# The last group of scores turned by TensorE with its values in two column halves, 26 batches' statistics aggregated by themselves, and fifteen unread matmuls

**Trace summary.** The page is one execution under the profiler, slowest core; times in us unless marked ns, Lnnn a source line. Parts: engine busy times, 40 slices in busy tenths (PEclk is TensorE's granted clock), DMA queues, the critical chain, the costliest instruction groups (busy, mean ns, idle before and its releaser), DMA issues.

```text
span 881.0 us, 14493 instructions
## 1 busy us (share of the span) xinstructions
PE 817.6 (93%) x3817; PEld 679.2 (77%) x3817; DVE 797.9 (91%) x962; ACT 713.0 (81%) x1040; POOL 690.3 (78%) x329
## 2 busy tenths in 40 slices
PE   1087999999999999999999999999999999999995
PEld 1065888888888888888888888888888787888883
DVE  5789999999999999999999999999999988999981
ACT  3578888898888888898888888988888878888861
POOL 0016888898888888888888888988888887888984
PEclk9999999999999999999999999999999999999998
DMA  9908799998989899988899989899998887899794
GB/s 365 407 4 203 192 229 234 241 234 230 229 222 244 231 229 237 240 231 221 235 230 235 227 235 241 230 227 235 236 230 227 233 227 194 243 237 225 199 233 132
DMA packets 80671, 201.17 MB, mean 228 GB/s; under 512 B 27365, under 2 KB 27882, under 8 KB 80618
## 3 DMA queue, kind: packets, MB, share of 16 engines
q1 hardware_dynamic: 43968, 132.17, 52.9%
q10 hardware_dynamic: 36650, 68.45, 33.1%
HBM read 48.50 MB, written 17.83 MB: 75 GB/s over the span
## 4 chain that ended last, share of the span: by engine, by line
PE 87%; DMA 4%; DVE 3%; ACT 2%; issue 1%; SPq 1%; ACTq 0%; DVEq 0%
PE value_sums L823 38%; PE scores L799 13%; PE scores L800 13%; PE scores L801 13%; PE projected L779 6%; DMA turned<-in_x 3%; PE projected L772 2%; PE projected L774 2%; PE projected L773 2%; SPq L262 1%; DMA pt_low<-turned 1%; DVE neg_max L628 1%; ACT probs L512 1%; DVE turned L640 1%; DVE stats L562 0%
## 5 line engine op out<-in xcount | busy, mean ns | idle before, releaser
L341 POOL TENSOR_TENSOR pt_low<-pt_low,pt_high 128x1024 fp32r<-128x1024 f32 x256 | 614.2, 2408 | 119.6 <-ACT pt_high L476 118.4
L476 ACT CAST pt_high<-pt_low 128x1024 fp32r<-128x1024 f32 x256 | 267.7, 1046 | 92.9 <-DMA pt_low<-turned 77.2
L628 DVE TENSOR_REDUCE neg_max<-scores 128x1 f32<-128x1024 f32 x256 | 309.2, 1208 | 24.6 <-PE scores L801 24.4
L640 DVE STREAM_TRANSPOSE turned<-probs 128x1024 f32<-128x1024 f32 x256 | 313.1, 1223 | 1.0 <-ACT probs L512 1.0
L512 ACT ACTIVATE probs<-scores,neg_max 128x1024 f32<-128x1024 f32 x256 | 285.2, 1114 | 33.6 <-DVE neg_max L628 33.3
L799 PE MATMUL scores<-u_high,y_high 128*128 128x512 f32 x512 | 206.7, 404 | 7.9 <-ACT probs L512 7.3
L800 PE MATMUL scores<-u_low,y_high 128*128 128x512 f32 x512 | 200.4, 391 | 0.0
L801 PE MATMUL scores<-u_high,y_low 128*128 128x512 f32 x512 | 200.1, 391 | 0.0
L823 PE MATMUL value_sums<-pt_high,v_high 128*128 128x512 f32 x512 | 138.7, 394 | 8.8 <-ACT pt_high L476 6.7
L823 PE MATMUL value_sums<-pt_high,v_low 128*128 128x512 f32 x512 | 136.9, 390 | 0.0
L823 PE MATMUL value_sums<-pt_low,v_high 128*128 128x512 f32 x512 | 136.5, 389 | 0.0
(11 more groups left out here) (95 smaller groups left out, 521.6 us busy)
## 6 DMA issues: line engine op xcount, KB each, us to landing
pt_low<-turned SPq DMA_DIRECT2D x640, 128.0 KB, 3.7
pt_low<-turned ACTq DMA_DIRECT2D x384, 128.0 KB, 3.8
x_in<-in_x SPq DMA_DIRECT2D x32, 512.0 KB, 5.5
inv_rows<-inverses ACTq DMA_DIRECT2D x64, 256.0 KB, 3.5
out_dram<-x_in SPq DMA_DIRECT2D x32, 512.0 KB, 3.9
turned<-in_x SPq DMA_DIRECT2D x28, 512.0 KB, 7.6
inverses<-inv_blocks ACTq DMA_DIRECT2D x64, 16.0 KB
w_in<-in_w_kqv ACTq DMA_DIRECT2D x1, 192.0 KB
```

The lines of the kernel that those rows point to most:

```text
L341: nc.gpsimd.tensor_tensor(slab(pt_low[:, slot, a]), raw_slab(slot, a), slab(pt_high[:, buf, a]).bitcast(F32), ALU.subtract).then_inc(pt_lo ...
L476: nc.scalar.copy(pt_high[:, buf, a].rearrange("p m i -> p (m i)"), raw_slab(slot, a)).then_inc(pt_high_ready, 1)
L628: nc.vector.tensor_reduce(neg_max[:, j % SMALL:j % SMALL + 1], scores[j % 2][:, :], axis=AX.X, op=ALU.max, negate=True).then_inc(max_ready, 1)
L640: nc.vector.transpose(turned[:, buf, :, :, t, :].rearrange("p q m i -> p m q i"), probs[:, j % PROBS, :].rearrange("p (m q j) -> p m q j", ...
```

**Old kernel.**

| what | before |
|---|---|
| time, median of 3 runs | 885.28 us |
| profiled execution, its own time | 882.88 us |
| span of its profile | 881.0 us |
| mean granted TensorE clock | 0.994 |
| TensorE busy | 817.6 us (93%) |
| VectorE busy | 797.9 us (91%) |
| ScalarE busy | 713.0 us (81%) |
| GpSimd busy | 690.3 us (78%) |
| chain that ended last | PE 87%, DMA 4%, DVE 3%, ACT 2% |
| one matmul of a score, 128x512 (L800) | 391 ns mean |

**Reference program.**

```python
# x: (32, 128, 32, 32) float32
mean = jnp.mean(x, axis=(0, 2, 3), keepdims=True)
var = jnp.var(x, axis=(0, 2, 3), keepdims=True)
t = (x - mean) * jax.lax.rsqrt(var + EPS)
t = t * gamma[None, :, None, None] + beta[None, :, None, None]
t = t.reshape(B, C, H * W).transpose(0, 2, 1)
kqv = t @ W_kqv.T + b_kqv
q, k, v = jnp.split(kqv, 3, axis=-1)
attn = jax.nn.softmax(jnp.einsum('bnc,bmc->bnm', q, k) / scale, axis=-1)
o = jnp.einsum('bnm,bmc->bnc', attn, v)
o = o @ W_proj.T + b_proj
o = o.transpose(0, 2, 1).reshape(B, C, H, W)
return o + x
```

**Change tried.** The last group of the last pair (four tiles) is no longer transposed by VectorE and moved by DMA. Its four exponentials stay in four buffers, TensorE transposes each in eight 128x128 blocks into banks of PSUM (two projection banks or a score bank), ScalarE takes the high part and VectorE the low part from there. Its value products are two sets of 24 matmuls with 256 columns, and outputs follow per set; the last batch's store is two transfers. VectorE inverts the last row sums at a step of its own, and the inverses go to a buffer of their own. The early aggregate covers 26 batches in place of 29 and stands after the first of VectorE's last five batches in place of the third. Fifteen unread matmuls run in place of twelve. Cut to its core:

```diff
-WARM_UP = 12
+WARM_UP = 15
-LATE_DVE, LATE_ACT = 2, 1
+LATE_DVE, LATE_ACT = 4, 2
+LAST_TILES, LAST_SLOT = (0, 1, 3, 2), (PAIRS * PAIR_GROUPS - 1) % RING
+LAST_TURNS, LAST_HIGHS, LAST_LOWS = {16: 0, 17: 1, 18: 3, 20: 2}, {17: 0, 18: 1, 19: 3, 21: 2}, {18: 0, 19: 1, 20: 3, 22: 2}
+LAST_SUMS, LAST_READ, LAST_VALUES = 16, 20, 24
...
+        last_rows = y_low[:, 0, 0:BANK].bitcast(F32)
+        last_probs = (probs[:, 0, :], probs[:, 1, :], u[:, 0, :], u[:, 1, :])
+        last_banks = (projections, scores[0], projections, scores[1])
+        last_sum_banks = (value_sums[last_buf], scores[0])
...
-            moves(PAIRS * PAIR_GROUPS - 1, 1, (PAIRS * PAIR_GROUPS - 1) % RING)
...
+            def last_high_part(n):
+                act.wait_ge(last_turned, LAST_TILES.index(n) + 1)
+                act.wait_ge(highs_used, PAIRS * PAIR_GROUPS - 2)
+                act.wait_ge(pt_low_ready, (PAIRS * PAIR_GROUPS - 2) * BLOCKS)
+                nc.scalar.copy(pt_high[:, last_buf, n].rearrange("p m i -> p (m i)"), last_banks[n][:, :]).then_inc(last_high, 1)
...
+                if last and j == LAST_SUMS:
+                    dve.wait_ge(exp_ready, PAIRS * PAIR)
+                    invert_sums(pair, PAIR - 1)
...
-                    if j <= PAIR:
+                    if j <= (PAIR - GROUP if last else PAIR):
                         turn_blocks(pair, j - 1)
...
+            def last_low_part(n):
+                dve.wait_ge(last_high, LAST_TILES.index(n) + 1)
+                nc.vector.tensor_tensor(pt_low[:, LAST_SLOT, n].rearrange("p m i -> p (m i)"), last_banks[n][:, :],
+                                        pt_high[:, last_buf, n].rearrange("p m i -> p (m i)").bitcast(F32),
+                                        ALU.subtract).then_inc(last_low, 1)
...
+            def last_turn(n):
+                pe.wait_ge(exp_ready, PAIRS * PAIR - GROUP + max(n, LAST_TILES[0]) + 1)
+                if n == 0:
+                    pe.wait_ge(proj_low, nth_chunk(BATCHES - 1, V1) + 1)
+                if n == 2:
+                    pe.wait_ge(last_low, 1)
+                for m in range(TILES):
+                    done = nc.tensor.transpose(last_banks[n][:, m * P:(m + 1) * P], last_probs[n][:, m * P:(m + 1) * P],
+                                               ident[:, :])
+                done.then_inc(last_turned, 1)
+
+            def last_values(half):
+                tiles = slice(half * (GROUP // HALVES), (half + 1) * (GROUP // HALVES))
+                sums = last_sum_banks[half][:, 0:BANK // HALVES]
+                pe.wait_ge(last_high, (half + 1) * (GROUP // HALVES))
+                pe.wait_ge(out_ready, PAIRS * PAIR_GROUPS - 2)
+                for n, (v, pt, t) in enumerate(VALUE_PRODUCTS):
+                    if n == LOW_FROM:
+                        pe.wait_ge(last_low, (half + 1) * (GROUP // HALVES))
+                    done = nc.tensor.matmul(sums, v[:, 1, t * CHANNELS:(t + 1) * CHANNELS],
+                                            pt[:, LAST_SLOT if pt is pt_low else last_buf, tiles, t, :],
+                                            start=(n == 0), stop=(n == len(VALUE_PRODUCTS) - 1))
+                done.then_inc(last_sums, 1)
...
+                    if j in LAST_TURNS:
+                        last_turn(LAST_TURNS[j])
...
+            for half in range(HALVES):
+                last_values(half)
```

More of the change, by code:

```diff
@@ L36 @@
 PREVIOUS_LOW = 0
+LAST_TILES, LAST_SLOT = (0, 1, 3, 2), (PAIRS * PAIR_GROUPS - 1) % RING
+LAST_TURNS, LAST_HIGHS, LAST_LOWS = {16: 0, 17: 1, 18: 3, 20: 2}, {17: 0, 18: 1, 19: 3, 21: 2}, {18: 0, 19: 1, 20: 3, 22: 2}
+LAST_SUMS, LAST_READ, LAST_VALUES = 16, 20, 24
+HALVES = 2
 SMALL = 8
-WARM_UP = 12
+WARM_UP = 15
 PROBS = 2
@@ L66, in lagged, with final, lagged_slab @@
     return (pair, g) if g >= 0 else (pair - 1, g + PAIR_GROUPS)
+def final(event):
+    return isinstance(event[0], int) and event == (PAIRS - 1, PAIR_GROUPS - 1)
+def lagged_slab(pair, j, lag):
+    event = lagged(pair, j, lag)
+    return None if event and final(event) else event
 def nth_chunk(batch, k):
@@ L153, in attention_program @@
         scores = [psum(f"scores{k}", [P, TOKENS]) for k in range(2)]
-        projected = [psum(f"projected{k}", [P, BANK]) for k in range(2)]
+        projections = psum("projected", [P, 2 * BANK])
+        projected = [projections[:, k * BANK:(k + 1) * BANK] for k in range(2)]
         value_sums = [psum(f"value_sums{k}", [P, BANK]) for k in range(2)]
@@ L204, in attention_program @@
         out_ready = sem("out_ready")
+        last_turned = sem("last_turned")
+        last_high = sem("last_high")
+        last_low = sem("last_low")
+        last_spread = sem("last_spread")
+        last_sums = sem("last_sums")
+        last_scaled = sem("last_scaled")
         MOVE_COUNT = 16 * BLOCKS
         block = ctx.enter_context(nc.Block())
+        last_rows = y_low[:, 0, 0:BANK].bitcast(F32)
+        last_probs = (probs[:, 0, :], probs[:, 1, :], u[:, 0, :], u[:, 1, :])
+        last_banks = (projections, scores[0], projections, scores[1])
+        last_buf = (PAIR_GROUPS - 1) % 2
+        last_sum_banks = (value_sums[last_buf], scores[0])
         def raw_slab(slot, a, rows=slice(0, P)):
@@ L310, in _ @@
                 pair_moves(pair, pair, last=pair == PAIRS - 1)
-            moves(PAIRS * PAIR_GROUPS - 1, 1, (PAIRS * PAIR_GROUPS - 1) % RING)
[L312 to L316, removed]
+            store(PAIRS - 1, 0)
+            for half in range(BANKS):
+                sp.wait_ge(out_ready, (PAIRS - 1) * PAIR_GROUPS + GROUPS + half + 1)
+                at = x_slot(PAIRS - 1, 1) + half * BANK
+                sp.dma_start(out_v[:, BATCHES - 1, half * BANK:(half + 1) * BANK], x_in[:, at:at + BANK],
+                             ).then_inc(out_stored[1], 16)
+            sp.wait_ge(out_stored[0], 16 * PAIRS)
+            sp.wait_ge(out_stored[1], 16 * (PAIRS + 1))
         @block.gpsimd
@@ L346, in step @@
                 for a in range(BLOCKS):
-                    event = lagged(pair, j, SLAB_LAG + a)
+                    event = lagged_slab(pair, j, SLAB_LAG + a)
                     if event:
@@ L382, in batch_moments @@
                 nc.scalar.activation(probs[:, 1, :], stat_in[:, k, :], ACT.Square, bias=neg_means[:, b:b + 1], scale=1.0,
-                                     accum_out=batch_stats[:, b + b // EARLY_ACT, 2:3]).then_inc(act_stat_in_used, 1)
+                                     accum_out=batch_stats[:, b + (b >= EARLY_ACT), 2:3]).then_inc(act_stat_in_used, 1)
             for k in ACT_SLOTS:
@@ L409, in _ @@
                     batch_moments(rnd, k)
-                    if rnd == STAT_ROUNDS - 1 and k == ACT_SLOTS[0]:
+                    if rnd == STAT_ROUNDS - 2 and k == ACT_SLOTS[-1]:
                         nc.scalar.mul(batch_stats[:, 0:EARLY_ACT, 1:2],
@@ L413, in _ @@
                                       ).then_inc(early_ready, 1)
-            nc.scalar.mul(batch_stats[:, EARLY_ACT + 1, 1:2], neg_means[:, EARLY_ACT:EARLY_ACT + 1], -1.0,
+            nc.scalar.mul(batch_stats[:, EARLY_ACT + 1:, 1:2],
+                          neg_means[:, EARLY_ACT:].rearrange("p (b one) -> p b one", one=1), -1.0,
                           ).then_inc(act_stats_ready, 1)
@@ L489, in lagged_act_moves @@
                 for a in range(ACT_MOVES_SLABS):
-                    event = lagged(pair, j, ACT_MOVES_LAG + a)
+                    event = lagged_slab(pair, j, ACT_MOVES_LAG + a)
                     if event:
@@ L505, in read_inverses, with read_last_inverses, exponentials @@
                               ).then_inc(inv_spread, 16)
-            def exponentials(tile, j):
+            def last_high_part(n):
[3 more added lines that the diff above has]
+                nc.scalar.copy(pt_high[:, last_buf, n].rearrange("p m i -> p (m i)"), last_banks[n][:, :]).then_inc(last_high, 1)
+            def read_last_inverses():
+                g = PAIR_GROUPS - 1
+                act.wait_ge(inv_written[g % 2], 16 * PAIRS * 2)
+                act.dma_start(last_rows, inverses[g, 0:GROUP].rearrange("t a i -> (t a i)").partition_broadcast(P),
+                              ).then_inc(last_spread, 16)
+            def exponentials(tile, j, last=False):
                 act.wait_ge(max_ready, tile + 1)
-                after(act, turned_ready, tile - 1)
+                g, t = divmod(j, GROUP)
+                if not (last and g == PAIR_GROUPS - 1 and t >= PROBS):
+                    after(act, turned_ready, tile - 1)
                 s = j % SMALL
-                nc.scalar.activation(probs[:, j % PROBS, :], scores[j % 2][:, :], ACT.Exp, bias=neg_max[:, s:s + 1],
+                prob = last_probs[t] if last and g == PAIR_GROUPS - 1 else probs[:, j % PROBS, :]
+                nc.scalar.activation(prob, scores[j % 2][:, :], ACT.Exp, bias=neg_max[:, s:s + 1],
                                      scale=1.0, accum_out=row_sum[:, s:s + 1]).then_inc(exp_ready, 1)
@@ L524, in step @@
```

(40 more changed lines are left out.)

**Forecast.** The DMA moves were taken to bind the end; without them TensorE would run nearly without a gap. Savings of 3.2 us (end, mean of 1.4 to 5), 0.2 (aggregate) and 0.7 (clock) made 4.1: 881.2 us, range 876.5 to 885.0.

**Effect.** Run time went down by 0.89%.

The changed kernel takes 876.19 us (median of 6 runs, 874.36 to 878.15) against 884.31 us for the kernel before (6 runs), a ratio of 0.9911 with a 95% interval of 0.9886 to 0.9935: faster by 8.1 us. The ratios leave out a run that lies more than 1.5% above the fastest of its kernel; that is one run in all, of 893.18 us, of the kernel with fifteen unread matmuls alone. The changed kernel's profiled execution took 875.55 us with a span of 873.7 us; before it was 882.88 us and 881.0 us.

What follows compares the result with a forecast made beforehand.

Steps and rivals of the forecast that it cites:

- the price of the transposes: In the last group on TensorE, eight transposes cost 1.8 us a tile, 7.2 in all, or half if recorded once.
- the DMA moves bind the end: At the end DMA moves, not TensorE, bind: the last 24 value matmuls start at 868.39, scores being done at 848.97.
- the same sum: End of the last matmul: 850.3 + 16.5 + 1.3 + 7.2 + 0.5 = 875.8, or 872.2 with cheap transposes, instead of 876.4.
- The stall ahead of the first transpose: TensorE, ready at 851.6, waits 1.3 us until VectorE frees the projection banks at 852.9, after the last exponential.
- What follows the last matmul: At the kernel's end, half-size output and store take about 3.8 us instead of 4.6.
- The low clock at the old end: The last 24 value matmuls before the change took 8.00 us, where 5.5 was expected from six taking 1.38.
- The start: Before the first scores: 0.2 us saved by the aggregates together, and 0.7 us by the clock, counted at even odds.
- the aggregate: At the start, the early one fills VectorE's wait for data, the final one gets 0.14 us more: together 0.2 saved.
- The clock term: Three more unread matmuls shorten TensorE's pause; if the clock holds, first scores come 1.3 us earlier, at even odds 0.7.
- The unread matmuls' 0.19 us a record: At the start, twelve unread matmuls took 0.19 us a record against 0.11 later, read as low clock after a pause.
- the other terms up to the last matmul: On TensorE at the end: three groups of 5.5 us from about 850.3, a 1.3 us stall and 0.5 for waits.

**Why the prediction was wrong.**

It forecast 881.2 us, with a range of 876.5 to 885.0. Measured were 876.19 us: the right direction and about twice the size, just past the range. The main cause of the gain is that the last group no longer waits for the DMA moves; the step that failed is the price of the transposes that replace them.

- **That the DMA moves bind the end** held, and their removal is the main cause of the outcome. With only the end changed, and the start of before, the kernel took 878.15 us in place of 884.56 (ratio 0.9934, 0.9911 to 0.9957), and the stretch from the last score to the span's end fell from 32.0 to 26.4 us. In the trace of the whole change this end makes 5.7 of the 7.3 us by which it differs from the trace of before.
- **The price of the transposes failed.** The prediction took it from four projection matmuls that took 0.89 us in eight records, and so charged eight transposes with 1.8 us a tile, 7.2 us in all; it named half of that as the other possibility and took the mean of the two. A float32 matmul of this kernel is two records, a float32 transpose of the same 128 columns is one: 1.07 us for the first tile and 0.87 us for each other, 3.7 us in all. With each transpose issued twice the end grew by 3.5 us, so this price was paid in full on the path. The term was too large by 3.5 us against the dearer price and by 1.7 us against the mean that the forecast used. With 3.7 in its place the same sum gives 850.3 + 16.5 + 1.3 + 3.7 + 0.5 = 872.3 us for the last matmul; the trace has 870.10 us in a run that was 1.6 us earlier at the last score, 871.7 us on that scale. The Trainium skill (TensorE: Matmul & The Clock Gate, Part 4: PE-mode transpose) describes a transpose as a MATMUL with the data as one operand and the identity as the other; the trace agrees, with eight records for eight blocks.
- **The stall ahead of the first transpose** was forecast as 1.3 us and shows as 0.97 us of idle TensorE. The last wait is for VectorE, which frees the projection banks with the low part of the values, as forecast. But what VectorE came from was not the last exponential, which was done at 849.84 us with its row sum: it was busy with the output of an earlier group until 850.22 us and took the inverse and the low part right behind it.
- **What follows the last matmul** was forecast as 3.8 us and is 3.6, from 4.6. Two sets in place of one make 0.5 us of the end: with one set of 512 columns the stretch from the last score to the span's end took 26.9 us in place of 26.4.
- **The low clock at the old end** was in the forecast's sum (8.00 against 5.5 us), though not as a term of its own. With the old wait filled with matmuls that nobody reads the last values took 5.75 us, at a granted clock of 1.00 in place of 0.70. So of the 5.7 us at the end, some 2.2 are clock that the wait for the moves had cost, 1.0 is the shorter output and store, and the remaining 2.5 are idle time less the transposes.
- **The start** was forecast as 0.2 us from the aggregate and 0.7 us from the clock. The aggregate came out about right: 0.17 us between the trace with fifteen unread matmuls alone and the one that also moves the aggregate, though in the changed kernel's trace the unread matmuls ended so late (6.17 us for the fifteen) that they took it back. The clock term was argued from one trace. The 1.57 us by which the first row maximum is earlier are 0.44 us from the last batch's data, which came earlier in that trace, and about 1.1 us from the clock, which had fallen in the trace of before. But in two other kernels with twelve unread matmuls, the one with only the end changed and the one with the old wait filled, it didn't fall. That three more matmuls prevent the fall fits the pauses seen ahead of the first projection (1.48 us where it fell, 0.95 us or less in all others) and isn't shown: the mean granted clock is 0.9940 over the 29 runs of the kernel before, 0.9943 over those with fifteen alone and 0.9948 over those with the whole new start, where by estimate the one fall of the trace, 3.2 us at half clock, makes some 0.002. By the times, fifteen matmuls alone gave 0.9962 (0.9938 to 0.9985), though their median is only 1.5 us lower, and fifteen with the moved aggregate 0.9985 (0.9966 to 1.0004), which should have been no slower. The start's share of the result stays open between nothing and some 3 us, the interval of the last.
- **The unread matmuls' 0.19 us a record** were read as a low clock, together with the first scores' 0.63 us. For the scores the granted clock of 0.50 shows it. Over the twelve unread matmuls the table gives 1.00, so there no row shows it, and why they are slow stays open.

The transposes are the largest single term of the miss, not all of it. Of the 5.0 us between 881.2 and 876.19, 1.7 are the transposes, 0.6 the other terms up to the last matmul, 0.2 what follows it, and 0.7 the start (1.57 us in the trace for 0.9). Another 1.0 is the level: the forecast started from 885.28 us, the median of three runs, where the six runs beside the changed kernel have 884.31 (and 29 later ones 884.56). The last 0.8 lies between the two traces, 7.3 us apart, and the medians, 8.1 apart.

**What to carry to other kernels.**

At the end of a kernel a pipeline's latency is no longer covered by later work, so a step that was cheap because other engines carried it can be replaced by one that costs the busiest engine time: here TensorE does 3.7 us more, and the kernel ends 5.7 us earlier. Price such a step by the same operation, not by one of the same shape: two records or one was the whole question. And a long wait of TensorE can cost more than its length: here one of 6.11 us cost some 2.2 us more, as the 24 matmuls behind it ran at a mean granted clock of 0.70.

**What the runs showed of the hardware.**

The clock fell in places that nothing in the change touches. In the kernel with only the end changed, the table by stretches (start and end, length, busy time of TensorE, its weight loads, VectorE, ScalarE and GpSimd, granted clock, DMA share, GB/s) around 700 us:

```profile
690.00:695.00 5.00, 5.00 (x28) 4.29 (x27) 4.38 (x5) 4.34 (x8) 5.00 (x3) 1.00 0.97 255
695.00:700.00 5.00, 3.15 (x14) 2.31 (x13) 4.64 (x6) 3.29 (x6) 3.13 (x3) 1.00 0.93 249
700.00:702.00 2.00, 2.00 (x6) 1.50 (x5) 1.21 (x3) 2.00 (x4) 1.81 (x1) 0.55 0.52 112
702.00:704.00 2.00, 2.00 (x7) 1.58 (x6) 0.89 (x1) 0.30 (x1) 1.62 (x1) 0.59 0.75 168
704.00:706.00 2.00, 2.00 (x10) 1.62 (x9) 1.58 (x3) 1.50 (x3) 0.76 (x1) 1.00 0.91 201
```

TensorE is busy for only 3.15 of the 5 us from 695 on, and then its clock is low, at a mean of 0.55 and 0.59 over the next four. This lies in the first pair of batches behind the loop, which took 53.5 to 56.8 us in all eight traces, where most others took 50.0 to 50.2 us. In six of the traces the clock fell to 0.50 once there. In that of the kernel before it stayed at 1.00, though TensorE was busy for only 3.26 of the same five us, and in that of the changed kernel it stayed too. What makes that pair slow wasn't tried. The 29 runs of the kernel before spread from 881.3 to 887.9 us, and the time goes with the clock: the eleven with a mean granted clock of 0.995 or more have a median of 883.8 us, the seven with 0.992 or less 886.5. Where in those runs the clock fell isn't known.

At the old end the granted clock fell to 0.50 late in the 6.11 us wait, and it was 1.00 where that wait was filled with matmuls that nobody reads. The Trainium skill (TensorE: Matmul & The Clock Gate, What's actually happening) says of the clock that the throttled state is the default and activity releases it. There the runs agree in direction. At the start the rows don't show it: in the kernel before, TensorE idled for 24.68 us ahead of the unread matmuls, and the granted clock of the table is 1.00 before and during them. Yet these records took 0.19 us each, where 48 of the same kind took 5.52 us, 0.115 each, in the filled wait, also at 1.00.
